# Maxima of the narrow attentions placed from ScalarE's DMA queue, with other steps for loads and placements

## What was changed

The two DMAs of a group's maxima move from SyncE's queue to ScalarE's, where they stand at the same step, behind that step's exponential and high part. In the window attention the projection of the next half's queries starts 16 instead of 12 steps before that half, and their placement stands 12 instead of 6 steps before it. The reading back of a half's outputs stands 14 steps (differential) or 10 steps (window) behind the half's last product instead of 5, and VectorE's reciprocals and GpSimd's sums, which are counted from it, move with it. Six more steps at the end hold what moved.

```diff
     GROUP = 2 * TILES * TPB
     LEAD, PV = GROUP + 6, 5
-    READ = 5
-    AHEAD, PLACED, SPLIT = (26, 10, 20) if shape.keys_each else (12, 6, 10)
+    AHEAD, PLACED, SPLIT = (26, 10, 20) if shape.keys_each else (16, 12, 10)
+    READ = 14 if shape.keys_each else 10
     INVERT, GAP = (9, 2) if shape.keys_each else (7, 1)
...
-            STEPS = ALL_TILES + LEAD + PV + 2
+            STEPS = ALL_TILES + LEAD + PV + 8
...
-                def place_shifts(g):
-
-                    sp.wait_ge(m_ready, g + 1)
-                    b, s, r, to, _ = place_of(GROUP * g)
-                    for part, m in enumerate((m_hi, m_lo)):
-                        line = 6 * W + 2 * part
-                        sp.dma_start(queries_in[line:line + 2, s // 2, to, :, :].rearrange("a r n -> a (r n)").bitcast(F32),
-                                     m[:, g % 2, :].bitcast(F32)).then_inc(m_placed[g % 2], 16)
...
                         if s == HALF * u - PLACED:
                             place(u)
-                    for g in range(ALL_TILES // GROUP):
-                        if s == GROUP * (g + 1) + 3:
-                            place_shifts(g)
                     for w in range(BANDS * HALVES):
...
+                def place_shifts(g):
+
+                    act.wait_ge(m_ready, g + 1)
+                    b, s, r, to, _ = place_of(GROUP * g)
+                    for part, m in enumerate((m_hi, m_lo)):
+                        line = 6 * W + 2 * part
+                        nc.scalar.dma_start(queries_in[line:line + 2, s // 2, to, :, :].rearrange("a r n -> a (r n)").bitcast(F32),
+                                     m[:, g % 2, :].bitcast(F32)).then_inc(m_placed[g % 2], 16)
...
                         if s == GROUP * (g + 1) + 1:
                             high_shift(g)
+                        if s == GROUP * (g + 1) + 3:
+                            place_shifts(g)
                     if projected(s, 2):
```

## The program it belongs to

```python
# window attention (16 heads, 4 key heads, window of 128)
scores = einsum('bhqd,bhkd->bhqk', q, k) / sqrt(16) + alibi + sliding   # masked above the diagonal
out = einsum('bhqk,bhkd->bhqd', softmax(scores), v) ... @ Wo

# differential attention (32 query heads from Wq1 and Wq2, 16 key heads, causal)
p = softmax(where(causal, einsum('bhqd,bhkd->bhqk', q, k2) / sqrt(16), min))
y = einsum('bhqk,bhkd->bhqd', p, v2);  y = y1 - sigmoid(x @ Wlam) * y2 ... @ Wo
```

## Where the time went without the edit

| what | value |
|---|---|
| time, median of 3 | 2379.5 us (2373.73 to 2384.2) |
| profiled execution | 2379.26 us, span 2377.2 us |
| TensorE busy | 1970.2 us (83%) |
| VectorE, ScalarE, GpSimd busy | 1333.8, 1080.6, 743.0 us |
| window attention's steps, 632 to 775 us | TensorE busy 121.83 of 143 us, ScalarE 70.02 |
| differential attention, 1880 to 2270 us | TensorE busy 336.65 of 390 us, ScalarE 206.43 |

### One profiled run, no edit

One profiled execution on the slowest core, in us unless ns is written; L12 is line 12 of the kernel. 1 busy time (PEld: TensorE's weight loads), 2 busy tenths in 40 slices (PEclk: granted clock), 3 DMA queues, 4 the chain that ended last, 5 costly groups with the idle time before them and its releaser, 6 DMA issues. The chain is left out here.

```text
span 2377.2 us, 36492 instructions
## 1 busy us (share of the span) xinstructions
PE 1970.2 (83%) x11757; PEld 1603.5 (67%) x11757; DVE 1333.8 (56%) x3404; ACT 1080.6 (45%) x2806; POOL 743.0 (31%) x829
## 2 busy tenths in 40 slices
PE   2689998696788679999599499999999579888956
PEld 1568887596576557888499388888887456666643
DVE  6767776323455567777511456566664456665643
ACT  1245554221354235555222377777774226565631
POOL 0344443232344245444123000000003134445531
PEclk9689999798799689999799799999999779999977
DMA  0200000795122200000299200000000023233211
GB/s 26 97 1 1 1 1 1 269 335 190 35 60 53 92 31 1 1 1 1 94 315 331 72 14 14 13 13 13 22 1 27 25 44 54 64 66 71 53 39 42
DMA packets 108241, 153.70 MB, mean 65 GB/s; under 512 B 13422, under 2 KB 65940, under 8 KB 107572
## 3 DMA queue, kind: packets, MB, share of 16 engines
q1 hardware_dynamic: 101492, 137.60, 19.7%
q0 software_dynamic: 4416, 12.06, 1.3%
q10 hardware_dynamic: 2176, 2.10, 0.3%
HBM read 118.76 MB, written 19.20 MB: 58 GB/s over the span
## 5 line engine op out<-in xcount | busy, mean ns | idle before, releaser
L1981 POOL TENSOR_TENSOR pt_lo<-grown,pt_hi 128x512 fp32r<-128x512 f32 (+1 forms) x192 | 191.4, 1007 | 291.4 <-ACT pt_hi L2050 290.5
L2151 DVE TENSOR_REDUCE shift<-ps 128x1 f32<-128x256 f32 (+3 forms) x384 | 170.1, 449 | 183.3 <-PE ps L2287 182.8
L851 POOL TENSOR_TENSOR prob<-prob,share 128x128 f32<-128x128 f32 (+3 forms) x256 | 184.4, 720 | 270.8 <-DVE share L905 269.9
L946 ACT ACTIVATE pt_hi<-ps 128x128 fp32r<-128x128 f32 (+3 forms) x256 | 112.1, 438 | 217.9 <-PE ps L1000 217.5
L898 DVE TENSOR_REDUCE shift<-ps 128x1 f32<-128x128 f32 (+3 forms) x256 | 125.0, 488 | 128.7 <-PE ps L992 123.3
L990 PE MATMUL ps<-kt,qt 128*128 128x128 f32 (+3 forms) x512 | 185.2, 444 | 0.2 <-ACT prob L937 0.2
L2307 PE MATMUL ps<-queries_in,keys_in 128*128 128x256 f32 (+3 forms) x384 | 151.4, 394 | 31.9 <-DMA queries_in<-m_lo 31.9
L1542 PE MATMUL ps<-xt,up 128*128 128x128 f32 x1472 | 175.3, 278 | 0.1
L1542 PEld LDWEIGHTS ps<-xt,up 128*128 128x128 f32 x1472 | 171.6, 195 | 0.5 <-issue 0.4
L2282 PE MATMUL ps<-keys_in,queries_in 128*128 128x256 f32 (+3 forms) x384 | 142.2, 373 | 28.3 <-DVE shift L2151 14.2
L2559 POOL TENSOR_TENSOR prob<-prob,share 128x512 f32<-128x512 f32 x32 | 35.8, 1118 | 405.6 <-DVE share L2712 405.6
(11 more groups left out here) (479 smaller groups left out, 5575.6 us busy)
## 6 DMA issues: line engine op xcount, KB each, us to landing
up<-in_L_ffn_w SPq DMA_DIRECT2D x92, 512.0 KB, 6.0
dn<-in_L_ffn_w SPq DMA_DIRECT2D x46, 512.0 KB, 5.0
outs<-o SPq DMA_DIRECT2D x24, 240.0 KB, 2.4
wq<-in_L_ffn_wq SPq DMA_DIRECT2D x2, 2048.0 KB
wo<-in_L_ffn_wo SPq DMA_DIRECT2D x2, 2048.0 KB, 15.8
given<-rows SPq DMA_DIRECT2D x4, 1024.0 KB
queries_in<-u SPq DMA_DIRECT2D x16, 256.0 KB
queries_in<-u SPq DMA_DIRECT2D x8, 512.0 KB
```

The source lines that it names most:

```text
L851: nc.gpsimd.tensor_tensor(prob[:, d, 0:keys(n)], prob[:, d, 0:keys(n)], share[:, d, :].to_broadcast([P, keys(n)]), ALU.mult).then_inc(p_no ...
L1981: G.tensor_tensor(pt_lo[halves(n)], grown[:, n % TPB, 0:queries_of(tile(n)[2])], pt_hi[halves(n)].bitcast(F32), ALU.subtract).then_inc(pt_ ...
L2151: V.tensor_reduce(shift[:, g % 2, n % GROUP:n % GROUP + 1], ps[:, SB + s_use(n) % 2, 0:keys], axis=AX, op=ALU.max, negate=True).then_inc(s ...
```

## On the chip

Run time went up by 1.7%.

The kernel with the change took 2420.03 us (median of four, 2415.96 to 2424.47) against 2377.89 us (median of four) of the kernel before: a ratio of 1.017, 95% interval 1.0151 to 1.0189. It is 42 us slower. The profiled execution took 2424.47 us, with a span of 2422.8 us.

The account below looks back on a forecast made before the run. TensorE was taken to set the pace in both narrow attentions, with 31.9 us of waits the most to win. Waits of 50 us meant 18 more, a third given back: 12 us slower, 2391.5 us, range 2365 to 2410.

Parts of the forecast that it names:

- The direction and the lateness: Both narrow attentions, every group: ScalarE issues the maxima 2.0 us later than SyncE; slower by over 0.5% got chance 0.42.
- The sum of the waits: TensorE's waits for the maxima in both narrow attentions: 16 x 1.8 + 16 x 1.3 = 50 us against 31.9.
- the window's 1.3 us per group: Window attention, with narrower tiles: TensorE waits 1.3 us for the maxima in each of 16 groups.
- The landing: Maxima's DMAs on ScalarE's queue: they land in 2.4 us, at about 2071.2 in the group shown; TensorE wanted them at 2069.44.
- The give-back: In the added waits VectorE catches up, so about a third of 18 us is given back, leaving 12 us.
- The ceiling: TensorE's wait at each group's first transposed score, 31.9 us in 15 of 32 groups, is the most to win.
- The new steps: Later reading back brings little, as SyncE runs ahead to it; other steps for large transfers should shorten late landings; no size.
- The way to the other side: ScalarE issues in far less time, its queue lands maxima early: some 20 us go, 2360 us; faster by over 0.5%: 0.23.

## Looking back

### Why the prediction was wrong

The main cause is the move of the maxima's DMAs to ScalarE's queue. With the same steps for loads and placements, the kernel took 2336.9 us with SyncE issuing them and 2420.0 us with ScalarE issuing them: 83 us. The new steps by themselves win 41 us of the kernel before; the queue turns that into a loss of 42. The 83 us have two causes. Holding SyncE's large transfers until the maxima had landed brought 43 us back (2377.4 us); issuing ahead of the exponential and the high part of the step brought 44 us back (2376.3 us); both together brought 75 us back (2345.5 us). The two overlap (43 and 44 make 87), since an earlier issue also comes ahead of some large transfers. In the profiled executions the hold gains mostly in the window attention (181 to 146 us, the differential 310 to 304), the earlier issue mostly in the differential one (310 to 280 us, the window 181 to 162).

Point by point:

- *The direction and the lateness.* It was said that ScalarE, which stands behind an exponential and a high part, would issue about 2.0 us later than SyncE, in every group, at the same 0.6 to 0.7 us per issue. Direction and mechanism were right, and the size a little high: the issue took 0.62 us, it came 1.3 to 1.9 us after the low part in 30 of 32 groups, where SyncE had mostly needed 0.03 us, and 29 of 32 groups waited instead of 15. The forecast let the issue wait until the high part had ended; it starts 0.03 us after the high part has begun.
- *The sum of the waits.* 50 us were forecast and 53.0 measured, but the agreement is in the sum only. The differential attention got 28.8 us in the forecast and showed 20.5, the window attention got 20.8 and showed 32.5. No row stood behind the window's 1.3 us per group; it was 2.0. That the sum came close is luck.
- *The landing, the first step that failed.* Every group was given one landing of 2.4 us, and a queue of their own was to shorten the late ones. Landings of 1.8 to 2.1 us were measured where nothing large was issued near, and 3.1 to 5.6 us where SyncE issued the placement or the reading back within some three microseconds. Those two now meet the maxima in 11 of the 16 groups of the window attention, and the placement in 6 of the 16 of the differential one: SyncE no longer stands behind the maxima's semaphore. That it would run ahead was said, but taken for a missing gain and not for a cost. The Trainium skill, "DMA: Bandwidth & Descriptors", section "Issuing engines are not separate DMA queues", says that DMAs of all issuing engines run on the same 16 DMA engines and interleave, and that another issuer saves only the issue time. The trace agrees: 3.90 us beside the large transfers, 1.76 us with them held. Its packet records show where the time goes: in these two groups the second DMA's packets began 2.1 us after its issue instead of 1.2, took 38 to 100 ns each instead of 25 to 27, and TensorE went on 1.5 us after the last of them instead of 0.4.
- *The give-back, the second step that failed.* 18 us of added waits were to shrink to 12 us of added time, since VectorE would catch up in them. In its place 21 us of added waits went with 42 us of added time. In the window attention 20 us more of waiting (12.6 to 32.5) went with 33 us more of time, TensorE's products there taking 143.4 instead of 127.3 us at a granted clock of 0.84 instead of 0.93. The clock is not the main part: with twenty products, overwritten afterwards, added ahead of each of these waits it returned to 0.94 and this stage was 9 us shorter, still 25 us above the kernel before, and the kernel took 2416.6 us, not told apart from 2420.0. Some 12 of the 46 us between the profiled executions lie outside the two attentions' transposed scores: 5 of them between the window attention's last one and the next layer's first load, where the last outputs are read back later; what the others are stays open.
- *The ceiling.* The 31.9 us of waits were called the most that the change could win. With the new steps and SyncE as issuer 28.9 us of waits went and the time fell by 41. In the differential attention 19 us of waits went with 31 us of time, TensorE being busy for 264.1 instead of 277.9 us at a granted clock of 0.98 instead of 0.94. So a microsecond of these waits stood for more than a microsecond of time, in both directions.
- *The new steps, mis-sized.* The later reading back was to bring little, since SyncE would run ahead to it, and the earlier placement got no term. With SyncE as issuer the new steps take the waits for the maxima from 31.9 to 3.0 us and the time to 2336.9 us: in the window attention the placement had been issued 2.1 us ahead of the maxima in one queue (landing 4.27 us), and now comes behind them. With ScalarE as issuer the same steps cost 27 us (2393.2 us with the old ones, 2420.0 with the new): 28 us more in the window attention, 13 less in the differential. Queue and steps act on each other, and the forecast had no term for that.
- *The way to the other side* was that ScalarE issues in far less time. It does not: 0.62 us, as on SyncE.

### What to carry to other kernels

A DMA queue that issues in order can be a guard: here a small transfer on which the next matmul waits was safe ahead of the large ones in the same queue (3.0 us of waits in all), and lost that place when it moved to another engine's queue (53.0 us). Before moving a small transfer, ask what its old queue held back for it, and how late the new issuer comes to it; both are to be read in the trace, as the time from the producer's end to the issue and from the issue to the consumer's start. If it must move, issue it ahead of the engine's own work of that step, and give the large transfers a wait in place of the order they lost.

### What the runs showed of the hardware

- A DMA of 4 KB issued from ScalarE's queue let TensorE go on 1.76 us after its issue when nothing large was near, and 3.90 us after it when three transfers of 16 to 256 KB were issued from SyncE's queue within about a microsecond of it; 5.60 us when three of 128 KB were issued in the 1.5 us ahead of it (all in the window attention). A queue of its own did not protect it. The profile's duration of the issue is 0.62 us in all these cases: the Trainium skill, "Perfetto Trace Analysis", section "DMA Instruction — HWDGE (DVE, Sync)", says that the movement of the data is not in that duration, and the rows agree.
- ScalarE's issue does not stand behind the end of the activation ahead of it: with the high part started at 692.62 us and lasting 0.42 us, the issue started at 692.65 us; in the differential attention 2114.86 and 2114.89 us.
- Twenty 128x128 bf16 products ahead of each wait brought TensorE's granted clock in the stage of the window attention from 0.84 back to 0.94. The stage was 9 us shorter, and the time of the kernel was not told apart (2416.6 and 2420.0 us).
